# Expert outputs scatter-added in DRAM onto the attention result, in place of a final pass over all tokens

## The chip, the core and the metric

The kernel runs on one core of a Trainium2 chip. The time is that of the device for one execution in microseconds, as the median of the runs; a profiled execution gives the span from the first to the last instruction and everything that is read from the trace. Engines: PE (matrix), PEld (its weight loads), DVE (vector), ACT (scalar), POOL (GpSimd), SP (issues DMAs). SPq is SP's queue while it issues a DMA.

## The reference

One block with adaptive layer norm, of 32 batches of 256 tokens of 128 channels: attention with 16 heads of 8 channels in a window of 128, then a mixture of 8 experts of which each token uses 2.

```python
mod = (_silu(L0_c) @ L0_wmod).reshape(L0_c.shape[0], 6, 1, -1)
sa, ca, ga, sb, cb, gb = (mod[:, 0], mod[:, 1], mod[:, 2], mod[:, 3], mod[:, 4], mod[:, 5])
...
h = _layernorm(x, axis=-1) * (1 + ca) + sa
x = x + ga * _L0_attn_ref(h, L0_attn_Wq, ...)
h = _layernorm(x, axis=-1) * (1 + cb) + sb
x = x + gb * _L0_ffn_ref(h, L0_ffn_w_gate, L0_ffn_W1, ...)

# _L0_ffn_ref
gate = jax.nn.softmax(flat_x @ w_gate.T, axis=-1)
topk_scores, topk_idx = jax.lax.top_k(gate, TOP_K)
cw = (jax.nn.one_hot(topk_idx, N_EXPERTS, dtype=flat_x.dtype) * topk_scores[..., None]).sum(axis=1)
h = jax.nn.gelu(jnp.einsum('td,edh->teh', flat_x, W1) + b1, approximate=False)
y = jnp.einsum('teh,ehd->ted', h, W2) + b2
out = jnp.einsum('ted,te->td', y, cw)
```

`gb` is one row of 128 numbers for each batch; `cw` is one number for each token and expert.

## The kernel before

**Attention** runs over 16 chunks of two batches. Each chunk has 8 groups of four heads, and every engine runs through the same list of slots, one a group (`over_groups`, `slot`); a slot holds pieces of several groups and batches, staggered by up to 15 slots. For the softmax the maxima of each row go from DVE over PE (a transpose) and ACT (`nshiftT`, L1235) to four small DMAs that SP writes into `q_diag` (L519); PE waits for them before the second product of the scores (L1396). SP's queue also carries, in order within a slot: at the second group of a chunk the store of the values (L463), at the fifth their load into `v_slot` (L474), at the sixth four copies of 256 KB that spread the queries into `q_diag` (`spread_q`, L482), and once a batch the load of the residual rows `x_res` (L536) and the gate row `ga_all` (L538) and the store of the attention result to `x_mid` in DRAM (L542). The loads of a batch stand at the second and the sixth group of a chunk, at the sixth so right behind `spread_q`.

Some slots later, still inside this list, each batch goes through the second layer norm (`h2f` on ACT, L1273, and POOL, L703 and L707) into `h2_rows`, and through the choice of two experts. A row of `h2_rows` is the 128 channels, a token number and the gate of that choice, 130 numbers; there are two such rows for each token, one for each choice, and ACT makes the second as a copy of the first (L1279). POOL writes the rows by indirect DMA (L681), each to its expert's region of `x_expert` in DRAM.

**Experts.** 72 steps of 256 rows follow, each of one expert, in bodies of four (`over_steps`). A step: SP loads its rows into `xs` (L574, a ring of four), PE turns them (L1512), DVE copies the turned rows, copies the expert's weights to a ring (L1140) and works out the rows to write to (`turned`; `dest`, L1156, a ring of four, which waits until the scatter four steps back has landed). PE makes the hidden layer (L1526), ACT the gelu (L1297), PE the second product (L1544) one step later, DVE adds the second bias (`y_sum`, L1173), ACT multiplies with the gate of the row (`y_out`, L1304, a ring of two), and POOL writes 2x128 rows by indirect DMA to `y_token` (`scatter_y`, L742). `y_token` has one row for each token and choice, so no two scatters write the same row; rows of padding go to rows of their own behind them. A scatter waits only for the one two steps back.

**Final pass.** While the first steps run, SP loads all of `x_mid` into SBUF (`fin_x`, L582, 4.19 MB) and, a piece in each of 16 bodies, the rows of `gb` (L588). When the last scatter has landed (L594), SP loads `y_token` in 32 DMAs of 256 KB (`last_load`, L558); DVE and POOL add the two rows of each token, multiply with `gb` and add `x_mid` (`finish`, L417 to L429), and SP stores the result (`last_store`, L564).

Of the kernel before, what the change touches and what calls it, by code (L numbers as in the profile page):

```python
# [5 lines left out]
P = 128  # L6
# [4 lines left out]
ALU = mybir.AluOpType  # L11
# [32 lines left out]
ROW = E + 2  # L44
# [5 lines left out]
POOL_SETUP = 33  # L50

QUERY_SLOTS, KEY_SLOTS = (1, 2, 3, 4), (2, 3, 5, 6)
FIN = 4
# [66 lines left out]
def build(nc, x, wq, bq, wk, bk, wv, bv, w_gate, w1, b1, w2, b2, cond, wmod, out):  # L120
    with ExitStack() as ctx:
# [18 lines left out]
        x_mid = dram("x_mid", [NB, S, E])  # L140
# [3 lines left out]
        y_token = dram("y_token", [TOPK * TOK + 2 * TR, E])  # L144
# [74 lines left out]
        o_att = sb("o_att", [P, NBLK, E])  # L219
# [11 lines left out]
        h2_rows = sb("h2_rows", [P, 2, TOPK, NBLK, ROW])  # L231
        token_id = sb("token_id", [P, TOPK, NBLK])
# [5 lines left out]
        top_atf = sb("top_atf", [P, NBLK, TOPK])  # L238
# [120 lines left out]
        s_dup = sem("s_dup")  # L359
# [30 lines left out]
        s_dest = sem("s_dest")  # L390
        s_yout = sem("s_yout")
        s_ysc = [sem("s_ysc0"), sem("s_ysc1")]
        s_away = sem("s_away")
        s_fx = sem("s_fx")
        s_fl = [sem(f"s_fl{r}") for r in range(FIN)]
        s_fa = [sem(f"s_fa{r}") for r in range(FIN)]
        s_fb = [sem(f"s_fb{r}") for r in range(FIN)]
        s_fc = [sem(f"s_fc{r}") for r in range(FIN)]
        s_fs = sem("s_fs")
# [17 lines left out]
        def finish(eng, n, r):  # L417


            y = fin_y[:, r, 0, :, :]  # L420
            y_b = y.rearrange("p (b k) e -> p b k e", b=CB)
            x_t = fin_x[:, bass.ds(FIN * n + r, 1), :, :].rearrange("p o a e -> p (o a) e")
            gates_t = fin_gb[:, bass.ds(CB * (FIN * n + r), CB), :].unsqueeze(2).broadcast_to([P, CB, NBLK, E])
            apart(eng, s_fl[r], 16 * TOPK * (n + 1))
            eng.tensor_tensor(y, y, fin_y[:, r, 1, :, :], ALU.add).then_inc(s_fa[r], 1)
            apart(eng, s_fa[r], n + 1)
            eng.tensor_tensor(y_b, y_b, gates_t, ALU.mult).then_inc(s_fb[r], 1)
            apart(eng, s_fb[r], n + 1)
            eng.tensor_tensor(x_t, x_t, y, ALU.add).then_inc(s_fc[r], 1)  # L429
# [9 lines left out]
        def _(sp):  # L439
# [150 lines left out]
            for body in range(CHUNKS + 1, STEPS // SU):  # L590
                for u in range(SU):
                    tile_load(body, u)
# [982 lines left out]
```

## Time and profile before

| | |
|---|---|
| median of 3 runs | 1360.36 us (1359.61 to 1362.78) |
| span of the profiled execution | 1356.1 us |
| median less the span | 4.3 us |
| busy share PE, DVE, ACT, POOL | 80%, 69%, 52%, 47% |
| moved by DMA | 99.64 MB, mean 73 GB/s |

The profiled execution is known by its span alone; its own time around the span isn't given apart from the runs, so it is taken as the median, and the difference as what lies around the span. A busy share is a mean over stages that differ. A span on POOL is rough, and the ends of matmuls are modelled.

### The profile page before, as it was taken

How to read it: one execution, taken by the hardware profiler on the slowest of the kernel's cores; microseconds unless marked ns; L12 is line 12 of the kernel's file. 1: busy time of each engine (PE TensorE's matmuls, PEld its weight loads, DVE VectorE, ACT ScalarE, POOL GpSimd, SP SyncE). 2: the span in 40 equal slices, each digit the busy share in tenths (PEclk: the TensorE clock that was granted, in tenths of full speed). 3: DMA queues.
4: the chain of work that ended last, by engine and by line, in shares of the span. 5: the costliest groups of instructions: out<-in, count | busy, mean ns of one | idle time of the engine just before them, and what ended most of it. 6: DMA issues, size and time to landing. Idle time of an engine off the chain costs nothing.

```text
span 1356.1 us, 38570 instructions
## 1 busy us (share of the span) xinstructions
PE 1086.7 (80%) x11655; PEld 871.9 (64%) x11778; DVE 934.9 (69%) x3090; ACT 705.2 (52%) x1779; POOL 644.1 (47%) x897
## 2 busy tenths in 40 slices
PE   2598898988979788897988889889637999999930
PEld 1476676666757666675766667666427888888830
DVE  6575787868868786886878688778464555555546
ACT  1255565655646555565655566656413555555520
POOL 7012354545545454464544455456743555555443
PEclk9798899989989898898999889899858999999975
DMA  1326513323132331323323132331135222222249
GB/s 36 50 46 168 111 41 61 70 67 66 40 63 47 81 67 44 65 43 60 64 71 66 41 62 47 79 67 25 38 95 143 73 75 78 75 77 73 67 133 263
DMA packets 270849, 99.64 MB, mean 73 GB/s; under 512 B 143744, under 2 KB 265160, under 8 KB 270696
## 3 DMA queue, kind: packets, MB, share of 16 engines
q1 hardware_dynamic: 261992, 79.63, 27.5%
q0 software_dynamic: 8704, 17.97, 3.9%
q8 instruction: 95, 1.56, 0.5%
q14 instruction: 58, 0.48, 0.1%
HBM read 48.55 MB, written 31.70 MB: 59 GB/s over the span
## 4 chain that ended last, share of the span: by engine, by line
PE 35%; SPq 22%; issue 16%; DMA 10%; POOL 7%; DVE 7%; ACT 2%; DVEq 1%; POOLq 1%; ACTq 0%
SPq L519 9%; DMA y_token<-y_out,dest 6%; PE pO L1417 5%; PE pPa L1354 4%; SPq L474 4%; PE pS1b L1384 4%; PE pS1a L1384 4%; SPq L482 4%; PE pS2a L1396 3%; PE pS2b L1396 3%; POOL y_token L742 2%; PE pPb L1354 2%; DMA q_diag<-nshiftT 2%; SPq L536 2%; PE pS1b L1387 2%
## 5 line engine op out<-in xcount | busy, mean ns | idle before, releaser
L665 POOL TENSOR_SCALAR_AFFINE_SELECT probs<-probs 128x512 f32<-128x512 f32 x128 | 81.1, 634 | 453.8 <-ACT probs L1230 453.8
L742 POOL DMA_INDIRECT y_token<-y_out,dest x144 | 146.7, 1018 | 157.1 <-DVE row_gate L1157 77.5
L1007 DVE TENSOR_REDUCE row_max<-pS1b 128x2 f32<-128x512 f32 x256 | 174.3, 681 | 52.3 <-PE pS1b L1387 51.9
L1007 DVE TENSOR_REDUCE row_max<-pS1a 128x2 f32<-128x512 f32 x256 | 175.4, 685 | 37.9 <-PE pS1a L1387 31.1
L1230 ACT ACTIVATE probs<-pS2b 128x512 f32<-128x512 f32 x256 | 154.2, 602 | 89.4 <-PE pS2b L1396 88.5
L1230 ACT ACTIVATE probs<-pS2a 128x512 f32<-128x512 f32 x256 | 154.4, 603 | 79.0 <-PE pS2a L1396 78.6
L1396 PE MATMUL pS2a<-q_diag,k_pack 128*128 128x256 f32 x512 | 134.1, 346 | 64.4 <-DMA q_diag<-nshiftT 64.3
L1384 PE MATMUL pS1a<-k_pack,q_diag 128*128 128x256 f32 x512 | 132.6, 342 | 32.7 <-issue 17.5
L1544 PEld LDWEIGHTS pO<-w_ring,hidT 128*128 128x128 f32 x1152 | 138.6, 193 | 19.9 <-issue 17.8
L1544 PE MATMUL pO<-w_ring,hidT 128*128 128x128 f32 x1152 | 143.6, 278 | 8.0 <-DVE y_sum L1173 7.8
L681 POOL DMA_INDIRECT x_expert<-h_rows,row_i x128 | 127.1, 993 | 34.4 <-issue 34.1
L1417 PE MATMUL pO<-probs,v_slot 128*32 128x256 f32 x2048 | 141.5, 395 | 0.0
L1396 PEld LDWEIGHTS pS2a<-q_diag,k_pack 128*128 128x128 f32 x512 | 86.5, 211 | 75.8 <-DMA q_diag<-nshiftT 72.4
L1396 PE MATMUL pS2b<-q_diag,k_pack 128*128 128x256 f32 x512 | 130.7, 338 | 0.7 <-ACT probs L1230 0.6
L1384 PEld LDWEIGHTS pS1a<-k_pack,q_diag 128*128 128x128 f32 x512 | 82.0, 201 | 71.3 <-issue 39.7
L1384 PE MATMUL pS1b<-k_pack,q_diag 128*128 128x256 f32 x512 | 123.2, 324 | 0.0
L1304 ACT ACTIVATE y_out<-y_sum,row_gate 128x128 f32<-128x128 f32 x144 | 50.0, 394 | 127.5 <-DVE y_sum L1173 127.5
L1384 PEld LDWEIGHTS pS1b<-k_pack,q_diag 128*128 128x128 f32 x512 | 84.9, 205 | 40.7 <-issue 37.4
L1140 DVE COPY w_ring<-experts 128x1156 f32 x72 | 56.0, 778 | 50.4 <-issue 34.2
L1396 PEld LDWEIGHTS pS2b<-q_diag,k_pack 128*128 128x128 f32 x512 | 85.2, 208 | 1.5 <-ACT probs L1230 1.5
L1417 PEld LDWEIGHTS pO<-probs,v_slot 128*32 128x32 f32 x2048 | 56.9, 112 | 39.2 <-issue 8.1
L667 POOL TENSOR_SCALAR_AFFINE_SELECT probs<-probs 128x512 f32<-128x512 f32 x128 | 80.8, 631 | 0.0
(230 smaller groups left out, 2424.6 us busy)
## 6 DMA issues: line engine op xcount, KB each, us to landing
q_diag<-q_pack SPq DMA_DIRECT2D x64, 256.0 KB
xs<-x_expert SPq DMA_DIRECT2D x72, 130.0 KB, 2.2
q_diag<-nshiftT SPq DMA_DIRECT2D x512, 1.0 KB
fin_y<-y_token SPq DMA_DIRECT2D x32, 256.0 KB, 4.0
x_in<-in_L_attn_x_dram SPq DMA_DIRECT2D x16, 256.0 KB
v_rows<-v_tok SPq DMA_DIRECT2D x16, 256.0 KB, 2.4
v_slot<-v_rows SPq DMA_DIRECT2D x32, 128.0 KB
x_res<-in_L_attn_x_dram SPq DMA_DIRECT2D x32, 128.0 KB
```

The lines of the kernel that those rows point to most:

```text
L519: sp.dma_start(q_diag[row:row + 1, gp // CG, gp % CG, h, :].bitcast(F32).rearrange("o (k i) -> o k i", k=NBLK), nshiftT[NBLK * h:NBLK * h ...
L665: pool.affine_select(out=pr[:, :, P:2 * P], in_=pr[:, :, P:2 * P], compare_op=ALU.is_ge, fill=0.0, base=0, pattern=[[0, HG], [-1, P]], cha ...
L667: pool.affine_select(out=pr[:, :, 2 * P:3 * P], in_=pr[:, :, 2 * P:3 * P], compare_op=ALU.is_ge, fill=0.0, base=-1, pattern=[[0, HG], [1, P]],
L681: pool.indirect_dma_start(x_expert[:, :], bass.IndirectOffsetOnAxis(ap=row_i[:, b, k, e:e + 1], axis=0), h2_rows[:, b, e, k, :], None).the ...
L742: pool.indirect_dma_start(y_token[:, :], bass.IndirectOffsetOnAxis(ap=dest[:, (u - 1) % SU, k:k + 1], axis=0), y_out[:, (u - 1) % 2, k, :] ...
L1007: dve.tensor_reduce(row_max[:, g % 2, h, :], pS1[h % 2][:, :].rearrange("p (k j) -> p k j", k=NBLK), AX_X, ALU.max).then_inc(s_red, 1)
L1230: act.activation(probs[:, g % 2, h, :], pS2[h % 2][:, :], ACT.Exp).then_inc(s_exp, 1)
L1354: last = pe.matmul(pP[n][SLOT * h:SLOT * h + SLOT, c * P:(c + 1) * P].rearrange("p (g r) -> p g r", r=R), w_slot[:, n, 4 * i + c, :], head ...
L1384: pe.matmul(pS1[h % 2][:, k * S:(k + 1) * S], q_diag[:, par, s, h, k * P:(k + 1) * P], k_pack[:, par, s, :], start=True, stop=False, skip_ ...
L1396: last = pe.matmul(pS2[h % 2][:, k * S:(k + 1) * S], k_pack[:, g2 // CG, g2 % CG, k * P:(k + 1) * P], q_diag[:, g2 // CG, g2 % CG, h, :], ...
L1417: last = pe.matmul(pO[SLOT * h:SLOT * h + SLOT, 0:S], v_slot[:, g3 // CG, k, g3 % CG, h, :], probs[:, (g - 3) % 2, h, k * S:(k + 1) * S], ...
L1544: last = pe.matmul(pO[:, k * E:(k + 1) * E], hidT[:, q, c, k * P:(k + 1) * P], w, start=(c == 0), stop=(c == HC - 1))
```

## The change

`x_mid` becomes `x_sum`, the attention result with one row for each token and 512 rows behind them for padding. The experts' scatter adds to its rows (`compute_op=ALU.add`) in place of writing rows of its own. Since both choices of a token now add to the same row, POOL waits before each scatter until the one of the step before has landed. The output is then `x_sum`, which four DMAs copy from DRAM to DRAM; `finish`, `last_load`, `last_store`, `fin_x` and `fin_y` are gone.

The product with `gb` moves into the steps. A row of `x_expert` now has 261 numbers: 128 channels, 128 of `gb`, the token number, both chosen experts and both gates. There is one such row for each token in SBUF, written out twice, and ACT's copy for the second choice is gone. SP loads the row of `gb` into `h2_rows` once a batch (new L519). In a step DVE picks the gate of the step's expert (two instructions more), ACT makes `gb_gate` from the loaded rows and that gate, in place of `y_out`, and POOL multiplies it with `y_sum` before its two scatters. The slot of `xs` is free once `gb_gate` is made. `o_att` uses the memory of `h2f`.

```diff
-ROW = E + 2
+ROW = 2 * E + 5
+ID, PICK, GATE = 2 * E, 2 * E + 1, 2 * E + 3
...
 # SP, in a slot
                 if g % GB == 1:
                     B = GB * it + g // GB
+                    if live(B - 3, NB):
+                        apart(sp, s_sc, 16 * NBLK * TOPK * (B - 4))
+                        sp.dma_start(h2_rows[:, 1 - B_par(g), :, E:2 * E],
+                                     rows_of(mod_rows, B - 3)[:, 5:6, :].broadcast_to([P, NBLK, E])).then_inc(s_gb, 16)
                     if live(B, NB):
                         apart(sp, s_fin, B - 1)
                         sp.dma_start(x_res[:, B_par(g), :, :],
...
 # SP, expert steps and after them
-                apart(sp, s_dest, 2 * (st - SU + 1))
+                apart(sp, s_gbg, NBLK * (st - SU + 1))
                 sp.dma_start(xs[:, u, :, :],
                              x_expert[bass.ds(row, TR)].rearrange("(a p) w -> p a w", p=P)).then_inc(s_xs[u], 16)
...
-            for t in range(CHUNKS):
-                sp.dma_start(fin_x[:, t, :, :].rearrange("p (b k) e -> p b k e", b=CB),
-                             x_mid_tok[CB * t:CB * t + CB].rearrange("b p k e -> p b k e")).then_inc(s_fx, 16)
...
-            for r in range(FIN):
-                last_load(r, r)
...
+            whole = out.rearrange("b s e -> (b s e)").rearrange("(n p f) -> n p f", n=OUT_PARTS, p=P)
+            summed = x_sum[0:TOK].rearrange("t e -> (t e)").rearrange("(n p f) -> n p f", n=OUT_PARTS, p=P)
+            for n in range(OUT_PARTS):
+                sp.dma_start(whole[n], summed[n]).then_inc(s_out, 16)
+            sp.wait_ge(s_out, 16 * OUT_PARTS)
...
 # POOL, scatter_y
-                apart(pool, s_yout, NBLK * (st + 1))
+                q = (u - 1) % 2
+                done = SU // 2 * it + (u - 1) // 2
+                apart(pool, s_ysum, st + 1)
+                apart(pool, s_gbg, NBLK * (st + 1))
+                apart(pool, s_ysc[q], 16 * NBLK * done)
+                pool.tensor_tensor(y_out[:, q, :, :], y_sum[:, q, :, :], gb_gate[:, q, :, :], ALU.mult).then_inc(s_yout, 1)
+                apart(pool, s_yout, st + 1)
                 apart(pool, s_dest, 2 * st + 2)

-                apart(pool, s_ysc[(u - 1) % 2], 16 * NBLK * (SU // 2 * it + (u - 1) // 2))
+                apart(pool, s_ysc[1 - q], 16 * NBLK * (done + q))
                 for k in range(NBLK):
-                    pool.indirect_dma_start(y_token[:, :], ...
+                    pool.indirect_dma_start(x_sum[:, :], bass.IndirectOffsetOnAxis(ap=dest[:, (u - 1) % SU, k:k + 1], axis=0),
+                                            y_out[:, q, k, :], None, compute_op=ALU.add).then_inc(s_ysc[q], 16)
...
 # DVE, turned
+                for e in range(TOPK):
+                    dve.scalar_tensor_tensor(out=gate_of[:, e, :], in0=xs[:, x, :, PICK + e],
+                                             scalar=step_expert[:, bass.ds(st, 1)], in1=xs[:, x, :, GATE + e],
+                                             op0=ALU.is_equal, op1=ALU.mult).then_inc(s_away, 1)
...
-                dve.tensor_copy(row_gate[:, x, :], xs[:, x, :, E + 1]).then_inc(s_dest, 1)
+                dve.tensor_tensor(row_gate[:, x, :], gate_of[:, 0, :], gate_of[:, 1, :], ALU.add).then_inc(s_dest, 1)
...
 # ACT, expert_step
-                    act.wait_ge(s_ysum, st)
-                    after(act, s_ysc[q], 16 * NBLK * (SU // 2 * it + (u - 1) // 2))
+                    act.wait_ge(s_dest, 2 * st + 2)
+                    after(act, s_yout, st - 1)
                     for k in range(NBLK):
-                        act.activation(y_out[:, q, k, :], y_sum[:, q, k, :], ACT.Copy,
-                                       scale=row_gate[:, (u - 1) % SU, k:k + 1]).then_inc(s_yout, 1)
+                        act.activation(gb_gate[:, r, k, :], xs[:, u, k, E:2 * E], ACT.Copy,
+                                       scale=row_gate[:, u, k:k + 1]).then_inc(s_gbg, 1)
```

How POOL's instructions stand in two expert steps, near the end of the program where the counts are constants. Before:

```order
L742 DMA y_token<-y_out,dest 16896x128 [waits s_ysc1,s_dest,s_yout]
L742 DMA y_token<-y_out,dest 16896x128
L742 DMA y_token<-y_out,dest 16896x128 [waits s_ysc0,s_dest,s_yout]
L742 DMA y_token<-y_out,dest 16896x128
```

and with the change, `s_ysc0` and `s_ysc1` being the landings of the even and the odd steps:

```order
L703 TENSOR_TENSOR y_out<-y_sum,gb_gate 128x256 [waits s_ysc1,s_gbg,s_ysum]
L709 DMA x_sum<-y_out,dest 8704x128 [waits s_ysc0,s_dest,s_yout]
L709 DMA x_sum<-y_out,dest 8704x128
L703 TENSOR_TENSOR y_out<-y_sum,gb_gate 128x256 [waits s_ysc0,s_gbg,s_ysum]
L709 DMA x_sum<-y_out,dest 8704x128 [waits s_ysc1,s_dest,s_yout]
L709 DMA x_sum<-y_out,dest 8704x128
```

Each step has the product more, and its two DMAs wait for the landing of the step before, where they waited for the one two steps back.

SP's queue at the sixth group of a chunk in attention, in a late slot. Before:

```order
L482 DMA q_diag<-q_pack 32x8x256 [waits s_s2,s_q]
L482 DMA q_diag<-q_pack 32x8x256 x3
L536 DMA x_res<-in_L_attn_x_dram 128x2x128 [waits s_fin]
L538 DMA ga_all<-mod_rows 128x128
L542 DMA x_mid<-x_new 128x2x128 [waits s_fin]
L519 DMA q_diag<-nshiftT 1x2x128 [waits s_tmcp]
```

and with the change, where `h_rows` is `h2_rows`:

```order
L461 DMA q_diag<-q_pack 32x8x256 [waits s_s2,s_q]
L461 DMA q_diag<-q_pack 32x8x256 x3
L519 DMA h_rows<-mod_rows 128x2x128 [waits s_sc]
L523 DMA x_res<-in_L_attn_x_dram 128x2x128 [waits s_fin]
L525 DMA ga_all<-mod_rows 128x128
L529 DMA x_sum<-x_new 128x2x128 [waits s_fin]
L502 DMA q_diag<-nshiftT 1x2x128 [waits s_tmcp]
```

The load of the gate row stands between the queries' copies and the load of `x_res`, and all of it ahead of the small copies of the next group.

## Rows read from the trace of the kernel before

**Rows 1.** windows: busy us (instructions) per engine, granted clock, DMA share, GB/s

```profile
1060.00:1300.00 240.00, 232.87 (x1589) 209.88 (x1587) 128.09 (x481) 131.62 (x368) 126.01 (x124) 1.00 0.25 73
1308.00:1356.00 48.00, 0.00 (x0) 0.00 (x0) 30.77 (x36) 0.00 (x0) 16.47 (x12) 0.50 0.92 263
100.00:960.00 860.00, 737.73 (x8971) 570.48 (x9082) 663.67 (x2186) 508.69 (x1255) 420.23 (x651) 0.93 0.32 65
```

**Rows 2.** timeline of PE, two of four starts in a row

```profile
1278.51 1.99 PE L1544 MATMUL pO<-w_ring,hidT 128*128 128x128 f32 x16
...
1289.90 1.95 PE L1544 MATMUL pO<-w_ring,hidT 128*128 128x128 f32 x16
```

**Rows 3.** timeline of POOL: start, us, engine, line, operation, idle before, releaser

```profile
1018.43 0.96 POOL L742 DMA_INDIRECT y_token<-y_out,dest  x1 [15.75 <-ACT y_out L1304]
...
1156.82 0.96 POOL L742 DMA_INDIRECT y_token<-y_out,dest  x1 [0.68 <-issue]
1158.08 1.30 POOL L742 DMA_INDIRECT y_token<-y_out,dest  x1 [0.30 <-issue]
1161.47 1.11 POOL L742 DMA_INDIRECT y_token<-y_out,dest  x1 [2.08 <-DVE row_gate L1157]
...
1304.27 0.96 POOL L742 DMA_INDIRECT y_token<-y_out,dest  x1 [0.41 <-ACT y_out L1304]
```

**Rows 4.** timeline of DVE, chain of waits, and the tile y_token

```profile
1150.75 0.76 DVE L1140 COPY w_ring<-experts 128x1156 f32 x1 [0.80 <-PE pO L1544]
...
1153.02 0.16 DVE L1156 TENSOR_TENSOR dest<-parts,xs 128x2 int32<-128x2 f32 x1 [0.45 <-DMA y_token<-y_out,dest]
...
1150.55 2.37 DMA y_token<-y_out,dest
...
DMA to landing us min/median/max: 2.2/2.4/6.0
```

**Rows 5.** timelines of SP, PE and POOL where the expert steps start

```profile
1009.86 13.63 SPq L582 DMA_DIRECT2D fin_x<-x_mid  x16
...
1028.42 0.69 PE L1512 MATMUL pB<-ident,xs 128*128 128x128 f32 x2 [6.86 <-DMA xs<-x_expert]
...
1035.24 0.96 POOL L742 DMA_INDIRECT y_token<-y_out,dest  x1 [10.86 <-ACT y_out L1304]
```

**Rows 6.** chain of waits, and timeline of SP, at the final pass

```profile
1305.53 2.25 DMA y_token<-y_out,dest
...
1307.84 5.88 SPq L558 DMA_DIRECT2D fin_y<-y_token  x8
```

**Rows 7.** timelines of SP, ACT and PE in two chunks of attention

```profile
444.76 2.32 SPq L536 DMA_DIRECT2D x_res<-in_L_attn_x_dram  x1
...
452.59 0.80 PE L1396 MATMUL pS2a<-q_diag,k_pack 128*128 128x256 f32 x2 [4.04 <-DMA q_diag<-nshiftT]
...
497.13 0.26 ACT L1235 CAST nshiftT<-pB 8x128 fp32r<-8x128 f32 x1 [0.62 <-PE pB L1431]
...
498.09 4.06 SPq L482 DMA_DIRECT2D q_diag<-q_pack  x4
...
502.43 1.66 SPq L536 DMA_DIRECT2D x_res<-in_L_attn_x_dram  x1
...
509.37 0.51 PE L1396 MATMUL pS2a<-q_diag,k_pack 128*128 128x256 f32 x2 [3.04 <-DMA q_diag<-nshiftT]
...
531.59 0.38 SPq L536 DMA_DIRECT2D x_res<-in_L_attn_x_dram  x1
```

**Rows 8.** DMA issues by line: count, KB each, median us to landing

```profile
xs<-x_expert SPq DMA_DIRECT2D x72, 130.0 KB, 2.2
...
fin_y<-y_token SPq DMA_DIRECT2D x32, 256.0 KB, 4.0
```

**Rows 9.** groups of instructions: busy us, mean ns, idle before and releaser

```profile
L707 POOL TENSOR_TENSOR h_rows<-h2f,cs_all 128x256 f32<-128x256 f32 x32 | 23.5, 733 | 7.3 <-POOL h2f L703 6.7
...
L1304 ACT ACTIVATE y_out<-y_sum,row_gate 128x128 f32<-128x128 f32 x144 | 50.0, 394 | 127.5 <-DVE y_sum L1173 127.5
```

More of the change, by code:

```diff
@@ L289, in build @@
         parts = sb("parts", [P, 2, NBLK])
+        gate_of = sb("gate_of", [P, TOPK, NBLK])
+        gb_gate = sb("gb_gate", [P, 2, NBLK, E])
         row_gate = sb("row_gate", [P, SU, NBLK])
@@ L393, in build @@
         s_away = sem("s_away")
[L394 to L399, printed above, removed]
+        s_out = sem("s_out")
         NLD = 6
@@ L415, in build @@
         block = ctx.enter_context(nc.Block())
[L417 to L429, printed above, removed]
         x_tok = x.rearrange("b (k p) e -> b p k e", p=P)
-        out_tok = out.rearrange("b (k p) e -> b p k e", p=P)
-        x_mid_tok = x_mid.rearrange("b (k p) e -> b p k e", p=P)
+        x_sum_tok = x_sum[0:TOK].rearrange("(b k p) e -> b p k e", k=NBLK, p=P)
         def rows_of(ap, i, n=1):
@@ L512, in slot @@
                     late_load(g - 6)
+                if isinstance(it, int) and it == 0 and g == 6 + NE:
+                    for q in range(2):
+                        sp.dma_start(x_sum[TOK + TR * q:TOK + TR * q + TR].rearrange("(a p) e -> p a e", p=P),
+                                     pad_rows[:, :, 0:E]).then_inc(s_zero, 16)
                 if live(G - 1, GROUPS):
@@ L677, in slot @@
                         apart(pool, s_gate, B + 1)
-                        apart(pool, s_dup, B + 1)
+                        apart(pool, s_gb, 16 * (B + 1))
                     k = g % GB - 1
@@ L719, in slot @@
                     apart(pool, s_fin, B)
+                    apart(pool, s_h2, B)
                     pool.tensor_tensor(o_att[:, :, :].rearrange("p k (h d) -> p (k h) d", d=D),
@@ L1171, in expert_step @@
                     dve.wait_ge(s_y, st)
-                    after(dve, s_yout, NBLK * (st - 2))
+                    after(dve, s_yout, st - 2)
                     dve.tensor_tensor(y_sum[:, r, :, :], pO[:, 0:NBLK * E].rearrange("p (k e) -> p k e", k=NBLK),
@@ L1177, in _ @@
             over_steps(dve, expert_step)
-            dve.wait_ge(s_fx, 16 * 2 * CHUNKS)
-            with dve.Fori(0, CHUNKS // FIN) as it:
-                for r in range(FIN - 1):
-                    finish(dve, it, r)
         @block.scalar
@@ L1276, in slot @@
                     normalise(T + 2, par)
-                if j == 1 and live(B - 3, NB):
-                    q = (g // GB - 3) % 2
-                    act.copy(h2_rows[:, q, 1, :, 0:E], h2_rows[:, q, 0, :, 0:E]).then_inc(s_dup, 1)
                 if j == 2 and live(B - 3, NB):
```

98 lines of the change are left out of this document (33 added, 65 removed).

## The prediction

> **What bounds the kernel now.** I read the windows first, to cut the span into stages. Attention (100 to 960 us) has PE 86% busy and the DMA engines at 0.32. From 1060 to 1300 us, in the expert steps, PE is busy 232.87 of 240 us at full granted clock (1.00, the 2.4 GHz level) and the DMA engines are at 0.25. From 1308 us on PE does nothing and the DMA engines are at 0.92: the final pass [rows 1]. So the three stages have three limits. What the page calls the span is 1356.1 us; the median of the three runs is 1360.4 us, so 4.3 us lie around the span, and I keep them.
>
> Then the engines inside the expert steps. Four starts of the second matrix product in a row, from 1278.51 to 1289.90, lie 3.80 us apart, with no idle time of PE at any of them [rows 2]. Over the whole stage a step is a little longer: the first expert scatter starts at 1018.43 us and the last step's first one at 1304.27, that is 285.8 us for 71 steps, or 4.03 each [rows 3]; a stall of about 8 us at the start (below) makes 0.1 of that. POOL only issues two scatters a step, 0.96 us each with 0.30 between them, and then sits idle for 0.68 to 2.08 us [rows 3]. No scatter waits for the one before it. DVE waits for landings: it starts `dest` at 1153.02, 0.1 us after the scatter issued at 1150.55 has landed, 2.37 us later; but that wait is for the scatter four steps back and PE barely feels it [rows 4].
>
> Then the two ends of that stage. At its start PE stands still for 6.86 us, for an `xs` load that was issued behind the 16 loads of `fin_x`, which keep SP from 1009.86 to 1023.5; POOL's next scatter comes only after 10.86 us [rows 5]. At its end the last scatter, issued at 1305.53, takes 2.25 us to land; SP starts the final loads at 1307.84 and the span ends at 1356.1, so the final pass is worth 48.3 us [rows 6].
>
> Last, attention, at the place where the change adds a DMA to SP's queue. Once a chunk SP issues four 256 KB copies for `q_diag`; at 498.09 they take it 4.06 us, and the load of `x_res` behind them 1.66 us, where the same load takes 0.38 us half a chunk later, with the queue empty. Only behind these come the four small `q_diag<-nshiftT` copies: ACT had written their `nshiftT` at 497.13, and PE has waited 3.04 us for them when it goes on at 509.37. In the chunk before, PE waits 4.04 us at the same place [rows 7]. So at this one place in each chunk SP's queue sets PE's time.
>
> **The change, part by part.**
>
> *The final pass goes: minus 48.3 us, plus one copy.* Four DMAs move 4.19 MB from DRAM to DRAM. No row shows such a copy. The nearest: 16 loads of 256 KB, the same 4.19 MB, run from 1009.86 until the load behind them lands at 1028.4, 18.5 us or 227 GB/s [rows 5]; and the final pass moves 263 GB/s [rows 1], which would be 16 us. If reading and writing DRAM each count, 8.4 MB at 263 GB/s are 32 us. The new rows are long (16 pieces of 64 KB in each DMA, not 512 bytes), so I take 21 us plus some 2 us to land, 23; ends 16 and 32. DVE and POOL lose the adds of `finish`, which matters only there.
>
> *The start of the expert steps.* `fin_x` is not loaded any more, so the 8 us stall goes. It is not a gain by itself, since another chain paces the steps (next), and I count from the first scatter.
>
> *The scatter becomes a chain.* This is the term that decides. Now each scatter adds to rows in DRAM, and POOL waits, before it issues step st, until step st-1 has landed. The loop is: landing, wake POOL, issue, 0.30, issue, landing. The pieces: 0.96 and 0.30 [rows 3]; the wake-up before a DMA issue I take as 0.35 (0.30 of it is the gap that any issue has, the rest about the 0.1 us that DVE needs after such a landing); the landing, from the start of the second issue, is 2.37 us there and 2.4 in the median [rows 4]. With a plain write that would be 0.35 + 0.96 + 0.30 + 2.4 = 4.0 us, and 4.05 with the issues that take longer (one takes 1.30 us [rows 3]). That is already above PE's 3.8.
>
> What an accumulating write costs over a plain one, no row shows. From below nothing: the read of the old row runs beside that of the new one. From above a whole further trip to DRAM, as an `xs` load takes, 2.2 us [rows 8]. The scatter is small (64 KB), so only the delay counts, not the bytes, and a part of the trip (issue, completion) is paid once; I take a quarter of it, 0.5 us, so that the landing is 2.9 us and the step **4.6 us**; ends 4.05 and 6.2.
>
> The Trainium skill, in "DMA: Bandwidth & Descriptors" under "Anatomy of one DMA — SWDGE (gpsimd) path", puts such a DMA at 2.0 us fixed plus its bytes over 436 GB/s. By it the landing would be 2.15 us, an estimate, the loop 3.8 us, and the sum 1347 us in place of 1401.
>
> *The product with the gate row moves to POOL:* 0.73 us for 128x256 [rows 9], and 0.28 us from one dependent POOL instruction to the next. It is issued after the scatters of st-1 and runs while they land: 2.9 - 0.96 + 0.35 = 2.3 us are free, it needs some 0.4 + 0.73 + 0.4 = 1.5. It costs nothing, until the landing falls under 2.1 us; then POOL's own work, about 3.8 us a step, would be the bound. Once, at the first step, it adds 1.1 us. If the 0.76 us copy of `w_ring` on DVE holds it up [rows 4], 2.3 are needed and 2.3 are there.
>
> *ACT:* two `y_out` of 394 ns a step [rows 9] become two `gb_gate` of the same shape, which no longer wait for `y_sum`. Zero; ACT is busy 131.62 of 240 us [rows 1]. *DVE:* two more small instructions, 0.15 to 0.2 us each; at 128.09 of 240 us busy [rows 1], zero. *The `xs` loads* grow from 130 to 261 KB; loads of 256 KB land in 4.0 us [rows 8], and the slot is freed by `gb_gate` at least two steps (over 7.6 us) before it is needed. Zero.
>
> *Attention.* SP gets one more DMA a batch, 128 KB in 256 pieces, the size of `x_res`, placed right before it. With an empty queue it costs 0.38 us that nobody waits for. Once a chunk it stands behind the `q_diag` copies: there an equal load takes 1.66 us, in the chunk before 2.32 [rows 7], and all of it comes before the `nshiftT` copies for which PE waits. 14 such chunks (the first has no gate row yet, the last no spread) by 1.7 are **24 us**; ends 5 (14 by 0.38) and 32 (14 by 2.32). Its wait on `s_sc` is for scatters of a batch that went out a batch earlier. The scatters into `x_expert` carry rows of 1044 instead of 520 bytes: the number of rows, by which POOL writes an issue, is the same, and the bytes run on engines that are a third busy; the copy saved a batch on ACT is 128x256 elements, and PE waits for DMAs, not for ACT, where it waits longest. Zero both.
>
> **Sum.** First scatter 1018.4 + 24 + 1.1; second issue 1.3 later; 71 steps by 4.6, 326.6; landing 2.9: 1374.3. Copy 23, surroundings 4.3: **1401 us**, 3% slower. The saving of 25 us at the end is real, and is eaten once by SP's queue in attention and once more by the chain. Break-even is a step of 4.03 us with 24 us lost in attention and 4.29 us with 5.
>
> **The rivals.**
> - *The adding scatter lands like a plain one and SP's new DMA finds room: faster.* Step 4.05, attention 5 us: 1018.4 + 5 + 2.4 + 287.6 + 2.4 + 27.3 = 1343 us; 1336 with a copy of 16. For it: the DMA engines are at a quarter in this stage, so nothing queues. Against: the chain has no slack at all, each tenth of a microsecond costs 7 us. It decides once the landing stays under about 2.6 us. The page's fit above is this rival too. 23%.
> - *Both effects cancel:* step 4.05 with 24 us in attention, 1362 us. 7% for within 0.2%, which is about what a measurement of this kernel can tell from no change.
> - *The add costs a full trip:* step 6.2, 1018.4 + 24 + 2.4 + 440.2 + 4.6 + 27.3 = 1517 us; half a trip (5.1) gives 1438. For it: the row has to be read before it can be written. 15%.
> - *PE loses its clock,* because it waits in each step: after a wait of 4.04 us two matmuls took 0.80 us, where the same two took 0.51 after 3.04 us [rows 7]. At 0.80 to 0.51 throughout, PE's 3.8 us would be 6.0, about 1500. Against: the waits here would be under 1 us each. 7%.
> - Forecast, 1380 to 1437: 48%.
>
> **Range and chances.** 10% are left out below and about as much above: 1340 to 1490, since the two slow rivals reach from 1438 to 1517. Slower 0.48 + 0.15 + 0.07 = 0.70, faster 0.23, same 0.07.
>
> **What would show it.** In the expert steps the idle time before POOL's first scatter should end with the landing of the one before, the step be 4.6 us, PE's busy share there fall to some 82%. Landing of the adding scatter near 2.9 us. In attention PE's wait for `nshiftT` should grow by 1.7 us once a chunk, the stage by 24 us. The last stage should be one copy of 21 to 23 us. It is wrong if POOL still waits for `y_sum` or the chunk is as long as before.

## The result and the profile after

The changed kernel takes 1497.05 us (median of 4 runs, 1493.1 to 1502.3); the kernel before took 1361.57 us beside it (4 runs). The ratio is 1.0988, interval 1.0959 to 1.1016: 10% slower, where 1401 us were forecast with a range up to 1490. The profiled execution has a span of 1493.1 us.

The windows of three stages (busy us and instructions of PE, PEld, DVE, ACT and POOL, then granted clock, DMA share, GB/s), to be laid beside [rows 1]:

```profile
1100.00:1460.00 360.00, 262.73 (x1564) 227.09 (x1564) 159.50 (x593) 131.34 (x358) 234.51 (x180) 0.93 0.41 64
1477.00:1493.00 16.00, 0.00 (x0) 0.00 (x0) 0.00 (x0) 0.00 (x0) 0.00 (x0) 0.50 0.78 263
100.00:960.00 860.00, 724.70 (x8785) 562.05 (x8890) 646.17 (x2111) 485.78 (x1187) 404.22 (x626) 0.91 0.37 78
```

PE was busy 97% of the expert steps [rows 1, 2] and is busy 73% now, at a granted clock of 0.93 instead of 1.00. The DMA share there rose from 0.25 to 0.41 although fewer bytes a second move (64 GB/s, before 73). The last stage is a 16 us copy instead of 48 us of final pass. In attention the DMA engines moved 65 GB/s and move 78.

POOL and DVE in one expert step, from the timeline (start, us, engine, line, operation, idle before with its releaser); it answers to [rows 3, 4]:

```profile
1298.52 1.58 POOL L709 DMA_INDIRECT x_sum<-y_out,dest  x1 [1.78 <-DVE dest L1127]
...
1300.41 1.56 POOL L709 DMA_INDIRECT x_sum<-y_out,dest  x1 [0.30 <-issue]
...
1301.41 1.31 POOL L703 TENSOR_TENSOR y_out<-y_sum,gb_gate 128x256 f32<-128x256 f32 x1
...
1303.77 0.16 DVE L1127 TENSOR_TENSOR dest<-parts,xs 128x2 int32<-128x2 f32 x1 [2.27 <-DMA x_sum<-y_out,dest]
...
1304.52 1.58 POOL L709 DMA_INDIRECT x_sum<-y_out,dest  x1 [1.79 <-DVE dest L1127]
```

The chain of waits has the landing between them (start, us, what):

```profile
1300.41 3.34 DMA x_sum<-y_out,dest
1303.77 0.08 DVE dest L1127
```

From 1298.52 to 1304.52 is one step. The second issue starts at 1300.41 and lands at 1303.75; `dest` on DVE waits for that landing too and starts at once, which dates it on a second engine; POOL issues 0.77 us after it. So a step is 0.77 wake-up, 1.58 first issue, 0.31 to the second, 3.34 landing: 6.00 us. (The row names `dest` as POOL's releaser, as the event just before. In the last three steps, where DVE writes no `dest` any more, the rows name the landing: the issue at 1462.51 lands 3.29 us later, and POOL goes on 0.78 us after that.)

```profile
1466.58 1.58 POOL L709 DMA_INDIRECT x_sum<-y_out,dest  x1 [1.75 <-DMA x_sum<-y_out,dest]
```

POOL's product starts inside the second issue's row and ends at 1302.72, 1 us before the landing.

All scatters together, and the landings of the DMAs of the tile `x_sum` (144 of the 150 are scatters; the 13.0 is the last of the four output copies, which read it):

```profile
L709 POOL DMA_INDIRECT x_sum<-y_out,dest x144: 1561/1577/2122, 1046.1 to 1474.4; - x144
DMA to landing us min/median/max: 3.0/3.3/13.0
```

What one adding scatter is on the DMA engines shows in the queue rows of 1100 to 1300 us (packets, MB, share of 16 engines; then issues with the median us to landing). After:

```profile
q0 software_dynamic: 9504, 4.33, 25.0%
...
x_sum<-y_out,dest POOLq DMA_INDIRECT x67, 3.3
```

and the same stretch before:

```profile
q0 software_dynamic: 3296, 6.76, 9.6%
...
y_token<-y_out,dest POOLq DMA_INDIRECT x104, 2.3
```

9504 packets for 67 scatters are 142 each, 3296 for 104 are 32 each. The packet records of the traces have the sizes: before, as many packets of 4096 bytes as of 4 bytes, 16 and 16 to a scatter; after, eight of 512 bytes to each one of 4 bytes, 128 and 16 (144; 142 comes from the edges of the stretch). So for the same 64 KB the plain scatter puts eight rows into a packet, the adding one a single row. An adding scatter also takes 4.0 times the engine time (25.0% over 67 to 9.6% over 104).

In attention SP's queue at the place of [rows 7]:

```profile
513.21 3.80 SPq L461 DMA_DIRECT2D q_diag<-q_pack  x4
517.34 1.59 SPq L519 DMA_DIRECT2D h_rows<-mod_rows  x1
519.18 0.89 SPq L523 DMA_DIRECT2D x_res<-in_L_attn_x_dram  x1
```

The load of the gate row stands where the prediction put it and takes 1.59 us (1.66 was read off `x_res`), but the `x_res` load behind it takes only 0.89 us.

The end, from the timeline of SP, to be laid beside [rows 6]:

```profile
1477.74 2.54 SPq L565 DMA_DIRECT2D out_dram<-x_sum  x4
```

The copy starts as the last scatter has landed, and the span ends 15.4 us later.

### The profile page after: what moved, and what is told of

The parts are those of the page before. It is cut to its first block, busy times and chain, and to the rows that moved or that the text cites. A ratio compares the mean times of both kernels' runs of the same rounds, so it can differ in the third digit from the quotient of the medians.

```text
span 1493.1 us, 38942 instructions
## 1 busy us (share of the span) xinstructions
PE 1130.3 (76%) x11655; PEld 899.7 (60%) x11778; DVE 948.1 (63%) x3198; ACT 700.8 (47%) x1747; POOL 763.5 (51%) x956
## 4 chain that ended last, share of the span: by engine, by line
DMA 18%; PE 17%; issue 10%; SPq 9%; DVE 5%; DVEq 4%; POOL 2%; POOLq 1%; ACT 0%; ACTq 0%
DMA x_sum<-y_out,dest 16%; SPq L502 4%; PE pO L1377 3%; DVEq L1103 2%; PE pS1b L1344 2%; PE pS1a L1344 2%; DVE y_sum L1143 2%; PE pS2a L1356 2%; PE pPa L1314 2%; PE pS2b L1356 2%; SPq L461 1%; SPq L453 1%; DMA q_diag<-nshiftT 1%; PE pPb L1314 1%; SPq L519 1%
## 5 line engine op out<-in xcount | busy, mean ns | idle before, releaser
L625 POOL TENSOR_SCALAR_AFFINE_SELECT probs<-probs 128x512 f32<-128x512 f32 x128 | 81.2, 634 | 480.1 <-ACT probs L1195 479.9
L709 POOL DMA_INDIRECT x_sum<-y_out,dest x144 | 227.2, 1578 | 149.0 <-DVE dest L1127 116.5
L1504 PE MATMUL pO<-w_ring,hidT 128*128 128x128 f32 x1152 | 167.5, 306 | 107.9 <-DVE y_sum L1143 107.4
L1504 PEld LDWEIGHTS pO<-w_ring,hidT 128*128 128x128 f32 x1152 | 154.7, 216 | 133.5 <-ACT hidT L1259 107.3
L973 DVE TENSOR_REDUCE row_max<-pS1b 128x2 f32<-128x512 f32 x256 | 174.3, 681 | 52.8 <-PE pS1b L1347 52.5
L1264 ACT ACTIVATE gb_gate<-xs,row_gate 128x128 f32<-128x128 f32 x144 | 50.0, 394 | 236.2 <-POOL y_out L703 236.1
L1127 DVE TENSOR_TENSOR dest<-parts,xs 128x2 int32<-128x2 f32 x72 | 11.6, 161 | 167.5 <-DMA x_sum<-y_out,dest 167.5
L703 POOL TENSOR_TENSOR y_out<-y_sum,gb_gate 128x256 f32<-128x256 f32 x72 | 94.3, 1310 | 15.7 <-DVE y_sum L1143 15.7
```

The source lines that it names most:

```text
L625: pool.affine_select(out=pr[:, :, P:2 * P], in_=pr[:, :, P:2 * P], compare_op=ALU.is_ge, fill=0.0, base=0, pattern=[[0, HG], [-1, P]], cha ...
L703: pool.tensor_tensor(y_out[:, q, :, :], y_sum[:, q, :, :], gb_gate[:, q, :, :], ALU.mult).then_inc(s_yout, 1)
L709: pool.indirect_dma_start(x_sum[:, :], bass.IndirectOffsetOnAxis(ap=dest[:, (u - 1) % SU, k:k + 1], axis=0), y_out[:, q, k, :], None, comp ...
L973: dve.tensor_reduce(row_max[:, g % 2, h, :], pS1[h % 2][:, :].rearrange("p (k j) -> p k j", k=NBLK), AX_X, ALU.max).then_inc(s_red, 1)
L1504: last = pe.matmul(pO[:, k * E:(k + 1) * E], hidT[:, q, c, k * P:(k + 1) * P], w, start=(c == 0), stop=(c == HC - 1))
```

## The experiments

**Theory:** the step is the chain landing, wake-up, two issues, mis-sized because an adding scatter issues and lands more slowly than a plain one. **Rivals:** POOL's product, or POOL's own work, sets the step; SP's gate-row load, or the wider rows, slow attention. All ratios are to the kernel before on the same chip.

### The chain and the add, apart

**e1**, the changed kernel without the add (its sum is not formed, each write replaces the row):

```diff
-    y_out[:, q, k, :], None, compute_op=ALU.add).then_inc(s_ysc[q], 16)
+    y_out[:, q, k, :], None).then_inc(s_ysc[q], 16)
```

> The change with a plain write in the experts' scatter; POOL still waits for the landing of the step before (the sum with the attention result is left out, rows are overwritten). Theory A, the step of 5.95 us is the waiting chain (wake-up 0.75 + first issue 1.58 + gap 0.30 + landing 3.3), and the add itself lengthens the issue (1.58 for 0.96) and the landing (3.3 for 2.4): here issue 0.96, landing 2.4, step 0.75 + 0.96 + 0.30 + 2.4 = 4.4 us, and 1497 - 71 x 1.55 = 1387 us. Rival B, the issue is long because of the product on POOL or the ports, not because of the add: issue stays near 1.6, step 5.1 or more, over 1430 us.

Measured 1385.39 us, 1.0166 (1.0114 to 1.0217), and these rows of the tile `x_sum`:

```profile
L709 POOL DMA_INDIRECT x_sum<-y_out,dest x144: 958/988/1375, 1047.5 to 1366.7; - x144
DMA to landing us min/median/max: 2.2/2.3/12.9
```

This is as expected (1387 us, step 4.4). The add alone is 112 of the 135 us lost. With the chain kept the step is 4.5 us; the add makes it 6.0: each of the two issues is 0.6 us longer (one of them lies in the loop), the landing 1.0.

**e2**, the kernel before with the chain (POOL waits for step st-1):

```diff
-    apart(pool, s_ysc[(u - 1) % 2], 16 * NBLK * (SU // 2 * it + (u - 1) // 2))
+    apart(pool, s_ysc[u % 2], 16 * NBLK * (SU // 2 * it + (u - 1) // 2 + (u - 1) % 2))
```

> The kernel before, with POOL's scatter waiting for the landing of the step before instead of two steps back; nothing else. Theory A: step 4.4 us (wake-up 0.75, not the 0.35 of the prediction), so the expert stage is 71 x 0.5 = 35 us longer, about 1390 us less the stall at its start that is then hidden (8 us): 1385. If the wake-up of 0.75 is due to POOL's product in the change, the step is 4.0 and the time within 5 us of 1361.

Measured 1406.14 us, 1.0318 (1.0264 to 1.0372). The chain alone costs 45 us with plain writes, against a gain of 33 us in the last stage (48.3 less 15.4). The time is a miss by 21 us (1385 expected): the step is 4.4 us in most of the stage, but 4.7 on average. The first two are longer, behind the loads of `fin_x`, whose stall is not hidden as expected:

```profile
1018.12 0.95 POOL L742 DMA_INDIRECT y_token<-y_out,dest  x1 [15.77 <-ACT y_out L1304]
...
1025.47 0.96 POOL L742 DMA_INDIRECT y_token<-y_out,dest  x1 [5.13 <-DMA y_token<-y_out,dest]
...
1034.44 0.96 POOL L742 DMA_INDIRECT y_token<-y_out,dest  x1 [6.75 <-ACT y_out L1304]
```

Of the others one in four mostly takes 4.6 to 5.4 us, with a landing of up to 3.1 us. e1, which has no loads of `gb` rows beside its steps, has none of these, but no run tests that alone.

**e7**, two arrays for the sums of even and odd steps, so the wait for st-1 goes (only one of them reaches the output):

```diff
+        x_odd = dram("x_odd", [TOK + 2 * TR, E])
-                apart(pool, s_ysc[1 - q], 16 * NBLK * (done + q))
-                    pool.indirect_dma_start(x_sum[:, :],
+                    pool.indirect_dma_start((x_sum, x_odd)[q][:, :],
```

> The change with even steps added to x_sum and odd steps to a second array, so that a scatter waits only for the one two steps back; the second array is not added to the output. Theory A (the chain): the add costs POOL 2 x 1.88 = 3.76 us a step plus some 0.3 to 0.6 between the product and the first issue: step 4.1 to 4.4, 1497 - 71 x 1.7 = 1377 us. Rival C (the adds themselves limit, for instance the DMA engines or DRAM work slower with them): step stays above 5 us, over 1430 us.

Measured 1454.36 us, 1.0672 (1.0611 to 1.0733), step 5.4: a miss. The numbers are those of the rival, but it is POOL that limits, not the DMA engines. POOL now works in series:

```profile
1209.88 1.58 POOL L709 DMA_INDIRECT x_sum<-y_out,dest  x1 [1.74 <-DVE dest L1127]
1211.77 1.56 POOL L709 DMA_INDIRECT x_sum<-y_out,dest  x1 [0.30 <-issue]
1212.78 1.31 POOL L704 TENSOR_TENSOR y_out<-y_sum,gb_gate 128x256 f32<-128x256 f32 x1
1215.01 1.75 POOL L709 DMA_INDIRECT x_odd<-y_out,dest  x1 [0.92 <-POOL y_out L704]
```

From the first to the last of these rows are 5.13 us in which POOL waits for nobody else. So below the chain lies a second bound, POOL's own two issues with the product between them. No run takes the product away and nothing else, so its own share is not shown.

### The product, and what stands beside the landing

**e4**, the product on DVE behind `y_sum`, the chain kept:

```diff
 # POOL, scatter_y
-                pool.tensor_tensor(y_out[:, q, :, :], y_sum[:, q, :, :], gb_gate[:, q, :, :], ALU.mult)
 # DVE, expert_step, behind y_sum
+                    dve.tensor_tensor(y_out[:, r, :, :], y_sum[:, r, :, :], gb_gate[:, r, :, :], ALU.mult)
```

> The changed kernel with the product with the gate row on DVE behind y_sum, the chain kept. Theory (the chain of landing, wake-up, two issues sets the step at 5.95, and POOL's product of 1.3 us lies beside the landing): 1494 to 1500 us, no change. Rival (POOL's product is in the loop, as its busy share grew): 1.3 us less in each of 71 steps, about 1405 us.

Measured 1555.3 us, 1.142 (1.137 to 1.147): 58 us slower than the change, which neither the theory nor the rival expected. Its timeline:

```profile
1298.87 1.56 POOL L705 DMA_INDIRECT x_sum<-y_out,dest  x1 [3.53 <-DVE dest L1123]
...
1300.74 1.56 POOL L705 DMA_INDIRECT x_sum<-y_out,dest  x1 [0.30 <-DVE y_out L1145]
...
1301.63 7.59 SPq L550 DMA_DIRECT2D xs<-x_expert  x2
...
1305.01 0.16 DVE L1123 TENSOR_TENSOR dest<-parts,xs 128x2 int32<-128x2 f32 x1 [3.17 <-DMA x_sum<-y_out,dest]
1305.76 1.56 POOL L705 DMA_INDIRECT x_sum<-y_out,dest  x1 [3.47 <-DVE dest L1123]
```

The same chain, with a landing of 4.2 us (1300.74 to 1305.0) instead of 3.3. Two things differ from the change behind the second issue: POOL is idle, and the 261 KB `xs` load goes out 0.9 us after its start instead of 3.3, since `gb_gate` is free earlier. Four more kernels separate them.

**e14** and **e16** put an addition that nobody reads on POOL behind the two issues, of e4 and of e2:

```diff
+                pool.tensor_tensor(spare[:, :], spare[:, :], spare[:, :], ALU.add).then_inc(s_spare, 1)
```

> The changed kernel with the product on DVE (1555.3 us; landing 4.2 us from the start of the second issue, step 6.85), and on POOL, behind the two issues of each step, an addition of 128x256 into a spare tile that nobody reads. Theory (a landing comes later when POOL has nothing to do behind the second issue): the landing falls back to 3.3 us, the step to 5.95 or less, the time to 1490 to 1500 us, although POOL does more. Rival (it is the product on DVE, beside the issues, that delays the landing): landing 4.2, step 6.8, 1550 us or more.

> The kernel before with the wait for the scatter just ahead (1406.1 us, step 4.6 to 4.7), and on POOL, behind the two issues of each step, the same spare addition of 128x256. Theory (POOL idle behind an issue delays the landing): the step falls to 4.4 and the time to 1385 to 1392 us. Rival (POOL's idleness is no cause): 1404 us or more.

Measured 1551.69 us, 1.1416 (1.1277 to 1.1555), and 1407.72 us, 1.0357 (1.0312 to 1.0401). In both the rival came true: POOL's idleness is no cause.

**e17**, e4 with the load held back until the landing:

```diff
                 apart(sp, s_gbg, NBLK * (st - SU + 1))
+                if not isinstance(it, int) or it > 0:
+                    apart(sp, s_dest, 2 * (st - 1))
```

> The changed kernel with the product on DVE (1555.3 us), where the xs load of each step (261 KB) is issued 0.9 us after the start of the second scatter issue and so runs beside the landing; here SP also waits for the dest that follows that landing, so the load goes out once the scatter has landed, as it does in the changed kernel. Theory (the load beside it delays the landing of the adding scatter by 0.9 us): landing from the start of the second issue 3.3 instead of 4.2 us, step 5.9 to 6.0, time 1490 to 1500 us. Rival (something else in that order of work delays it): landing 4.2, step 6.8, 1550 us or more.

Measured 1491.38 us, 1.0951 (1.089 to 1.1012), with these rows:

```profile
1242.59 6.28 SPq L552 DMA_DIRECT2D xs<-x_expert  x2
...
1244.80 1.56 POOL L707 DMA_INDIRECT x_sum<-y_out,dest  x1 [0.30 <-DVE y_out L1147]
1248.12 0.16 DVE L1125 TENSOR_TENSOR dest<-parts,xs 128x2 int32<-128x2 f32 x1 [2.21 <-DMA x_sum<-y_out,dest]
1248.87 1.56 POOL L707 DMA_INDIRECT x_sum<-y_out,dest  x1 [2.51 <-DVE dest L1125]
```

The landing is 3.3 us again, and one wait more makes the kernel 64 us faster than e4.

**e18**, e4 with narrow rows, whose `xs` load is half as large (the product leaves the gate row out):

```diff
-ROW = 2 * E + 5
-ID, PICK, GATE = 2 * E, 2 * E + 1, 2 * E + 3
+ROW = E + 5
+ID, PICK, GATE = E, E + 1, E + 3
```

> The changed kernel with the product on DVE and narrow rows without the gate-row load (the product is taken from the row's other numbers, so the output isn't the reference's): its xs load is 130 KB instead of 261 KB, at the same early place. Theory (the load's packets stand between the scatter's on the DMA engines): a part of the 0.9 us stays, landing 3.6 to 3.9, step 6.2 to 6.5, time 1495 to 1520 us. Rival (not the load): landing 4.2 and 1535 us (1555 less the 20 us that narrow rows save in attention) or more.

Measured 1497.51 us, 1.0996 (1.0935 to 1.1057). Two landings in a row in its chain of waits:

```profile
1242.56 4.01 DMA x_sum<-y_out,dest
...
1249.20 3.68 DMA x_sum<-y_out,dest
```

The second is in the range expected, the first above it; the time is in its range too. So the load beside a landing is what delays it, by up to 0.9 us at 261 KB. The Trainium skill, "DMA: Bandwidth & Descriptors", "Queues, rings and completion order", has a DMA engine take turns between the queues that have work for it, a packet at a time. The delay fits that, as a scatter in 144 packets would meet many such turns, but no run here shows the turns themselves.

### Attention: the load or the rows

The yardstick is the time from the first to the sixteenth spread of queries (SP's `q_diag<-q_pack`): 846.0 us before (54.3 to 900.3), 868.8 after (56.7 to 925.5).

**e5** moves the gate-row load two groups later, out of the crowd behind the spread, with a semaphore for each buffer; **e6** has narrow rows and no load; **e10** has narrow rows and the load in its place, into a spare tile; **e13** is e6 with `o_att` in its own tile again. These three leave the gate row out of the product.

```diff
 # e5, SP's slot: the load of the gate row
-                if g % GB == 1:
+                if g % GB == 3:
 # e6, e10, e13
-ROW = 2 * E + 5
+ROW = E + 5
 # e10
-                        sp.dma_start(h2_rows[:, 1 - B_par(g), :, E:2 * E],
+                        sp.dma_start(gb_spare[:, :, :],
 # e13
-        o_att = h2f
+        o_att = sb("o_att", [P, NBLK, E])
```

> The change with SP's load of the gate row at the fourth and eighth group of a chunk, where the queue is empty, instead of behind the four copies for q_diag. If the load behind those copies makes attention 26 us longer: first expert scatter back from 1046 to about 1020 us, PE's wait for nshiftT as before the change, 1471 us. Rival D (the wider rows of x_expert, 1044 for 520 bytes, take the DMA engines from the small copies): stays at 1490 or more.

> The change without the gate row: rows of x_expert have 133 numbers, SP does not load the gate row, and ACT scales the token's own channels instead (the product with the batch's gate row is left out). Both theories on attention agree: the whole of the 25 us that a spread of the queries comes later after 15 chunks goes, the 16th at 900 to 904 us, and about 1465 us in all. If it stays at 915 or later, the cause is neither the load nor the rows (but the wait on h2_rows or the shared buffer of o_att).

> As the narrow rows, but SP loads the gate row at its place in the change, into a spare buffer that nobody reads. Theory A (the load behind the copies for q_diag sets PE's time): 14 x 1.7 = 24 us come back, the 16th spread at 924, 1489 us. Theory D (the wider rows in the scatter take the DMA engines): the load alone costs what moving it gave, 9 us: 16th spread at 909 to 912, 1474 us.

> Like the kernel with narrow rows and no gate load (1471.3 us; the product with the gate row is taken from the row's other numbers, so the output isn't the reference's), but o_att has its own tile again and waits no more for h2. It tells what the last 6 us lost in attention are. If the shared tile: the 16th spread of queries starts 844 to 846 us after the first, as in the kernel before, and the time is 1465 to 1468. If not: 850 us and 1471.

The last column is PE's wait for the small copies, in the rows of the tile `nshiftT` from 200 to 900 us.

| kernel | rows | load | us | ratio | 1st to 16th spread, us | PE's wait, us |
|---|---|---|---|---|---|---|
| changed | wide | in place | 1497.05 | 1.0988 (1.0959 to 1.1016) | 868.8 | 66.6 |
| e5 | wide | moved | 1488.35 | 1.0909 (1.0862 to 1.0956) | 860.0 | 52.5 |
| e10 | narrow | in place | 1482.68 | 1.0908 (1.089 to 1.0926) | 853.9 | 61.8 |
| e6 | narrow | none | 1471.33 | 1.0821 (1.0803 to 1.084) | 850.4 | 50.0 |
| e13 | narrow | none | 1475.8 | 1.0836 (1.0797 to 1.0875) | 853.6 | 50.9 |
| before | narrow | none | 1361.57 | 1 | 846.0 | 49.0 |

e5 came out at its rival's time (1490), not at 1471. In e10 the sixteenth spread, at 910.8 us, is that of the theory of the wide rows, while the time lies between both forecasts; e6 stays 6 us above its forecast. Both count. By the ratios, of four runs each, the load in its place costs 0.0079 where rows are wide and 0.0087 where they are narrow, which is 11 and 12 us, each within some 4 us; the wide rows cost 0.0080 with the load in place and 0.0088 without, again 11 and 12 us, of which some 4 lie in the expert steps (5.94 and 5.95 us a step instead of 6.01). By the spreads the load costs 8.8 (wide) and 3.5 (narrow), the rows 14.9 and 9.6. But each of these is one profiled execution, and they scatter: the attention of the kernel before gives 843.3 to 847.2 in five kernels, that of the change 862.1 to 869.7 in six. So the runs don't settle which of the two counts more. Against before, 4.4 us stay unexplained in e6; the shared tile is not their cause (e13 is no better than e6).

PE's wait goes mostly with the load. After, in e10 and in e6:

```profile
  PE pS2a L1356: 66.6, 25
...
  PE pS2a L1357: 61.8, 24
...
  PE pS2a L1351: 50.0, 24
```

Narrow rows shorten it by 5 us, moving the load by 14. By what path the wide rows cost their time was not traced.

### Wait less, and what is next

**e8** waits for step st-1 only where the expert changes (a third row of the table): within one expert no two scatters add to the same row. The product is on DVE, the load moved.

```diff
-                apart(pool, s_ysc[1 - q], 16 * NBLK * (done + q))
+                    extra = pool.value_load(table[0:1, 2, bass.ds(st, 1)], min_val=0, max_val=16 * NBLK)
+                    apart(pool, s_ysc[1 - q], 16 * NBLK * (done + q - 1) + extra)
```

> The change with three edits: POOL waits for the landing of the step before only where the expert changes (tiles of one expert have no row in common), the product is on DVE, the load of the gate row is at the quiet place. If the chain and POOL's own issues are the two bounds, a step is 2 x 1.88 + 0.3 to 0.7 (a value is loaded from the table each step) = 4.1 to 4.5, the time 1356 to 1383 us. If the adds themselves limit (DVE's wait for the landing four steps back, DMA engines), step near 5 as with two sums, over 1410 us.

Measured 1429.65 us, 1.0528 (1.0492 to 1.0563), a miss: the step is 5.2, in the range of the rival. In its timeline `dest` on DVE waits for landings, ahead of `w_ring` and `y_sum`; in the rows of the tile `x_sum`:

```profile
who waited for it (us, times):
  DVE dest L1133: 91.0, 55
```

**e11**, e8 with the write of `dest` behind `y_out`:

```diff
 # DVE, expert_step, behind y_sum and y_out
+                if live(st + 1, STEPS):
+                    destination(st + 1, (u + 1) % 2, (u + 1) % SU, SU // 2 * it + (u + 1) // 2)
```

> Like the kernel that waits only where the expert changes (1429.7 us), with DVE's write of dest, and so its wait for the scatter four steps back, put behind y_sum and y_out. Theory: that wait is what made its steps 5.2 us; moved, POOL's own two issues (1.56 + 0.30 each, some 0.3 between) set the step at 4.1 to 4.3, with 2 us more at each change of expert: 1429.7 - 71 x 0.95 = 1362 us (1352 to 1378), level with the kernel before. Rival: y_out, which has two buffers and waits for a scatter two steps ahead of it, or PE behind a slow DVE, takes its place: the step stays at 4.8 to 5.2 and the time at 1400 to 1430.

Measured 1389.39 us, 1.0194 (1.0167 to 1.0222), step 4.7: a gain of 40 us from the order alone, but 27 us above the time expected, between the two ranges. The wait that the rival named took the rest, as the tile `x_sum` shows:

```profile
who waited for it (us, times):
  DVE y_out L1158: 81.3, 46
```

Scatters and loads now follow each other closely, and most landings in its chain of waits take 4.0 to 4.7 us instead of 3.3:

```profile
1210.96 4.71 DMA x_sum<-y_out,dest
...
1219.77 4.23 DMA x_sum<-y_out,dest
...
1228.16 4.40 DMA x_sum<-y_out,dest
```

Whether the next scatter or the `xs` load beside them delays them was not separated. Even with the chain nearly gone the adding version is slower than the kernel before.

**e9** and **e12** apply to the kernel before what was learnt: e9 issues one `fin_x` load in each body instead of 16 ahead of the steps; e12 also writes `dest` behind `y_sum`.

```diff
-            for t in range(CHUNKS):
-                sp.dma_start(fin_x[:, t, :, :].rearrange("p (b k) e -> p b k e", b=CB),
-                             x_mid_tok[CB * t:CB * t + CB].rearrange("b p k e -> p b k e")).then_inc(s_fx, 16)
...
+                sp.dma_start(fin_x[:, bass.ds(it - 1, 1), :, :].rearrange("p o (b k) e -> p (o b) k e", b=CB),
+                             rows_of(x_mid_tok, CB * it - CB, CB).rearrange("b p k e -> p b k e")).then_inc(s_fx, 16)
 # e12: DVE, behind y_sum
+                if live(st + 1, STEPS):
+                    destination(st + 1, (u + 1) % 2, (u + 1) % SU, SU // 2 * it + (u + 1) // 2)
```

> The kernel before with the 16 loads of fin_x taken from the front of the steps and put one to a body. The stall of PE for the xs load (6.9 us) at the start of the steps goes: 1354 us, ratio 0.995. If the loads hold up the xs loads in the bodies instead, no change.

> The kernel before with one fin_x load in each body (1357.1 us alone) and DVE's write of dest, with its wait for the landing four steps back, behind y_sum. Theory: the steps of before take 4.03 us with PE's work at 3.80, and part of the gap is DVE held by a landing (timeline of before: 1.86 us idle before one dest, PE waits 0.76 us behind it); moved, the step is 3.85 to 3.95 and the time 1346 to 1352. Rival: PE catches up by itself, and the time stays at 1356 to 1358.

Measured 1357.13 us, 0.9984 (0.9971 to 0.9997), and 1341.35 us, 0.9852 (0.9827 to 0.9878). e9 gains 2 us where 7 were expected. e12 beats both kernels, and by more than expected. The same stretch before, in e9 and in e12:

```profile
1060.00:1280.00 220.00, 213.71 (x1458) 192.51 (x1457) 119.29 (x448) 120.29 (x337) 114.36 (x112) 1.00 0.26 76
...
1060.00:1280.00 220.00, 209.02 (x1429) 188.82 (x1428) 116.69 (x440) 118.11 (x332) 111.49 (x110) 1.00 0.31 89
...
1060.00:1280.00 220.00, 219.44 (x1528) 204.08 (x1526) 129.37 (x464) 131.59 (x354) 123.95 (x119) 1.00 0.33 92
```

In e9 PE is busy 5 us less than before: there the spread loads seem to cost a part of what they save at the start. In e12 it is busy 219.44 of 220 us. The first scatter issues at 1019.5 and the last step's at 1283.6: 3.72 us a step, where it was 4.03. The wait of `dest` for landings, 62.4 us in the whole kernel before, is 1.6 us here.

## Why the prediction was wrong, point by point

- **The scatter becomes a chain: right mechanism, wrong size. This step failed.** Foretold: 0.35 wake-up, 0.96 issue, 0.30, 2.9 landing, 4.6 us with the longer issues. Measured: 0.77, 1.58, 0.31, 3.34, 6.00 in the step shown, and (1472.5 - 1046.1) / 71 = 6.01 on average. The 71 steps took 426.4 us instead of 326.6, 100 us more; the other terms came out 4 us lower together, and so the sum fell 96 us short. The issue was priced by a plain scatter, with no range on it at all; e1 shows that the add itself costs 0.6 us of it. The wake-up was read off DVE, which starts within 0.1 us of a landing; POOL's DMA issue needs 0.7 to 0.8. The landing was bounded rightly, but the quarter of a trip that was added for the add was too little.
- **The rival of the full trip (step 6.2, 15%) came nearest to the step, for another reason:** it put the whole excess into the landing, where half of it is issue and wake-up. The range stopped 7 us short of the result, since no end of it held a dearer issue. The nearest time was that of the rival in which PE loses its clock, about 1500 us, and that is luck (below).
- **The product on POOL:** right in its kernel, it ends 1 us ahead of the landing. But beside an adding issue it takes 1.31 us instead of 0.73, and in e7 POOL's own work takes 5.1 us a step, not the 3.8 that the prediction gave it: it is the next bound.
- **Attention, +24 us: the sum was right (22.8), its cause in part, so the match is partly luck.** The wait that was named came: PE's wait for the small copies grew from 49.0 to 66.6 us between 200 and 900 us, and 14.1 of that goes with the load moved. But everything was put on this load, which costs 11 to 12 us by the ratios, and the wider rows were costed at zero because the engines were a third busy. Narrowing them saves as much again, some 4 us of it in the expert steps.
- **The final pass:** -48.3 us was right. The copy takes from 1477.7 to the end of the span, 15.4 us, not 23: just under the lower end, 16. The windows row has the same 263 GB/s for it as for the final pass [rows 1], and 4.19 MB at that rate are 16 us: the copy pays for its bytes once, and the case in which reading and writing each count did not come.
- **The Trainium skill's fit** ("DMA: Bandwidth & Descriptors", "Anatomy of one DMA — SWDGE (gpsimd) path"), an estimate of 2.15 us for this landing: a plain scatter comes near, 2.3 in e1, an adding one does not, 3.3. The measurement decides. (The sum by this fit, given as 1347 us, comes to 1344 with the terms shown.)
- **PE loses its clock (about 1500 us):** the time is near, the cause is not. The granted clock of the steps fell only to 0.93, and PE is busy 73% of them and waits for `y_sum`: it stays off the chain.
- **The start stall, ACT, DVE:** as foretold, nothing of them shows in the time.
- **That PE barely feels the wait of `dest` before the change:** wrong. e12 moves that wait behind `y_sum` and is 16 us faster than e9.

## What to carry to other kernels

Before a buffer of separate results is replaced by an accumulating one, count the waits that this makes serial, and multiply the loop (landing, wake-up, issue) by the number of steps; a saving that is paid once rarely covers it. Price an accumulating DMA by its own issue and landing, never by a plain one's. And look for an engine that waits for a landing ahead of work that others need, even where the bounding engine seems 97% busy: moving one small instruction behind `y_sum` was worth 16 us to the kernel before with its loads spread (e12 against e9).

## What was not expected of the hardware

- An adding scatter of 128 rows of 512 bytes takes POOL 1.56 to 1.58 us to issue, a plain one 0.96; it makes 144 packets instead of 32, and lands 3.3 instead of 2.3 us after the start of its issue.
- A 261 KB load issued beside such a landing delays it to 4.2 us, so taking 1.3 us of work off POOL made the kernel 58 us slower (e4), and adding a wait made it 64 us faster (e17). With scatters and loads closely in a row most landings in the chain of waits take 4.0 to 4.7 us (e11).
- POOL starts a DMA issue 0.7 to 0.8 us after the landing that it waits for, where DVE starts 0.02 to 0.1 us after it.
- A DRAM-to-DRAM copy of 4.19 MB in four DMAs takes 15.4 us from the first issue.

That two adding scatters to the same rows may not be in flight together was not tried. The Trainium skill says so in "DMA: Bandwidth & Descriptors", "Rules for kernel authors": an accumulate reads its destination and writes it later, and what lands in between is lost; no run here shows it.
